# A GNN attention and FFN kernel: one flat step order per engine, fc2 of batch 0 in the work banks, the next-layer bias of batch 0 on VectorE

## The chip, the cores and the metric

One Trainium2 chip; the same program runs on 8 cores, core e with two of the sixteen batches and with expert e's FFN weights. The time is device microseconds of the slowest core. Nothing is exchanged between cores. The kernel before has a median of 164.26 us over 3 runs (164.2 to 164.73).

## The reference

Per batch of 512 tokens by 256 features, in float32:

```python
x = x + gnn(layernorm(x), adj)       # 4 heads of 64; scores masked by adj, softmax over 512, times v, times Wo, + bo
x = x + ffn(layernorm(x))
# ffn(x'):  normed = layernorm(x') * ln_g + ln_b
#           a = normed @ attn_w.T + attn_b + x'
#           h = gelu(a @ fc1_w[e].T + fc1_b[e])         256 -> 1024
#           y = h @ fc2_w[e].T + fc2_b[e]               1024 -> 256
#           return gelu(y @ next_w.T + next_b)
```

## The kernel before

Every float32 operand of a product is split into a high part (rounded to the fp32r type) and a low part (the rest), and a product is three passes: high by high, high by low, low by high. So each tile that PE makes in PSUM is read twice: ScalarE (ACT) copies the high part out, VectorE (DVE) subtracts it to get the low part. GpSimd (POOL) splits the big FFN weights, turns the adjacency bytes into masks, makes reciprocal roots for the layer norms and does most softmax divisions. SyncE (SP) issues every DMA.

A step is (kind, batch, index). Per batch there are 16 softmax tiles (4 heads by 4 blocks of 128 query rows). One tile passes through: PE `scores` (L629, L630: two matmuls of 512 columns), DVE `mask` (L1009: mask, and row minimum into `shift`), ACT `exp` (L796), DVE `inv` (L1016), a `divide` (POOL L1177, or DVE L1021, or ACT L802, by the table DIVIDER), PE `turn` (L639: four 128x128 transposes into `pT_ps`), ACT `phi` (L763, `pT_hi`), DVE `plo` (L921, `pT_lo`). Four tiles make a head; then PE `values` (L653, L654: eight matmuls into `o_ps`), ACT `second` and DVE `add` (L1034) put the two halves together. After four heads: ACT `o`, a low part on POOL, PE `wo`, DVE `residual` (L1045) and `stats2`, POOL `roots2`, DVE `normn` and `normy` (L948), PE `nT` and `yT` (L537), ACT and DVE `n` (L921, `nT_lo`), PE `attn` (two times six matmuls, L520), DVE `attended`, `a`, then PE `fc1` (8 tiles), ACT `gelu` (L855, the high copy behind it), DVE `h`, PE `fc2` and `fc2b` (the two column halves, L695), ACT and DVE `y2`, PE `next` and `nextb` (L712, L715, and L724 for the bias as a matmul of 33 rows), ACT `z` (L871, gelu), DVE `result` (L1077), a store by SP.

The order on each engine is a slot loop: slot s has fixed places for scores of tile s+3, mask of tile s+2, exp of tile s, inv and divide of tile s-1, turn of tile s-3, phi and plo of tile s-4, and tables (PE_STEPS and the like) put the other steps into gaps between these places. So the softmax tiles come in one rhythm on all engines and anything else is fitted in around them. Engines meet through semaphores. Three PSUM banks (`work_ps`) serve all products but scores, turns and values, which own two, two and one. fc2 of batch 0 sums up in the two score banks and so waits for the last mask; fc2 of batch 1 sums up in the two pT banks.

The adjacency and weight DMAs all go through SP's queue in the order x, wqkv, adjacency 0, x, wqkv, wqkv, columns, w_sq, b_o, b_next, adjacency 1, then fc1 (once the qkv weights are split, L502), then fc2 (once fc1 is split). `columns` holds the small per-feature vectors; the step `shift` (PE, 8 matmuls of one column, then DVE) needs it and w_sq.

Of the kernel before, what the change touches and what calls it, by code (L numbers as in the profile page):

```python
# [23 lines left out]
P = 128  # L24
# [6 lines left out]
SLOTS = 55  # L31
# [3 lines left out]
    'pool', 'dve', 'pool', 'pool',  # L35
    'pool', 'pool', 'pool', 'pool',
    'pool', 'pool', 'pool', 'pool',
    'pool', 'pool', 'pool', 'pool',
# [4 lines left out]
)
PE_START = [('xT', 0, 0), ('xT', 0, 1), ('qk', 0, 0), ('qk', 0, 1), ('qk', 0, 2)]
PE_STEPS = {
    (0, 1): [('qk', 0, 3)],
    (2, 2): [('v', 0, 0)],
    (5, 0): [('v', 0, 1)],
    (5, 2): [('xT', 1, 0)],
    (6, 2): [('xT', 1, 1)],  # L50
    (8, 0): [('shift', 0, 0)],
    (9, 0): [('values', 0, 0)],
    (11, 0): [('qk', 1, 0), ('qk', 1, 1)],
    (13, 0): [('values', 0, 1)],
    (14, 2): [('qk', 1, 2), ('qk', 1, 3)],
    (18, 0): [('values', 0, 2)],
    (22, 0): [('values', 0, 3)],
    (22, 1): [('v', 1, 0)],
    (24, 0): [('v', 1, 1)],
    (24, 2): [('wo', 0, 0)],  # L60
    (25, 2): [('wo', 0, 1)],
    (26, 2): [('values', 1, 0)],
    (28, 2): [('values', 1, 1)],
    (29, 0): [('nT', 0, 0), ('nT', 0, 1)],
    (29, 2): [('yT', 0, 0)],
    (30, 0): [('yT', 0, 1)],
    (31, 0): [('attn', 0, 0)],
    (31, 1): [('attn', 0, 1)],
    (33, 0): [('values', 1, 2)],
# [1215 lines left out]
```

## Time and profile before

| | us |
|---|---|
| median of 3 runs | 164.26 |
| the profiled execution, its time | 164.52 |
| its span on core 3, the slowest | 162.8 |
| span of the other cores | 161.6 to 162.4 |
| PE busy in the span | 147.3 (90%) |
| DVE busy | 116.5 (72%) |
| ACT busy | 108.5 (67%) |
| POOL busy | 70.8 (43%) |
| the chain that ended last: PE, DVE, ACT | 48%, 18%, 12% of the span |

The shares are averages over stages that differ. How to read them: the 40 slices of the page show when an engine is full; the chain of waits shows which engine the end hangs on at each moment; the timeline gives the starts, and the distance from one start to the next on the same engine is what a step costs there when the engine is full (the durations overlap a little).

### The profile page before, as it was taken

How to read it: one execution, taken by the hardware profiler on the slowest of the kernel's cores; microseconds unless marked ns; L12 is line 12 of the kernel's file. 1: busy time of each engine (PE TensorE's matmuls, PEld its weight loads, DVE VectorE, ACT ScalarE, POOL GpSimd, SP SyncE). 2: the span in 40 equal slices, each digit the busy share in tenths (PEclk: the TensorE clock that was granted, in tenths of full speed). 3: DMA queues.
4: the chain of work that ended last, by engine and by line, in shares of the span. 5: the costliest groups of instructions: out<-in, count | busy, mean ns of one | idle time of the engine just before them, and what ended most of it. 6: DMA issues, size and time to landing. Idle time of an engine off the chain costs nothing.

```text
span 162.8 us, 2367 instructions; the slowest of 8 cores (161.6 to 162.8 us)
## 1 busy us (share of the span) xinstructions
PE 147.3 (90%) x752; PEld 115.3 (71%) x752; DVE 116.5 (72%) x275; ACT 108.5 (67%) x213; POOL 70.8 (43%) x85
## 2 busy tenths in 40 slices
PE   6577979999999798999786999999999999999992
PEld 2266647878867575889565778889888688788771
DVE  5666899999898998999999966616874923532122
ACT  3113989999999999998658789626055429960131
POOL 1454889777966974791753291008330000000000
PEclk9955799999999999999999999999999999999998
DMA  5797042000000062000000000000000020000003
GB/s 117 227 245 193 26 160 100 4 4 0 0 0 0 0 167 96 0 0 4 0 0 0 0 2 0 6 0 0 0 4 0 0 97 0 4 0 32 0 0 129
DMA packets 6510, 6.58 MB, mean 40 GB/s; under 512 B 481, under 2 KB 6242, under 8 KB 6498
## 3 DMA queue, kind: packets, MB, share of 16 engines
q1 hardware_dynamic: 6498, 6.43, 13.7%
q8 instruction: 6, 0.10, 0.3%
q14 instruction: 6, 0.05, 0.1%
HBM read 5.38 MB, written 1.05 MB: 40 GB/s over the span
## 4 chain that ended last, share of the span: by engine, by line
PE 48%; DVE 18%; ACT 12%; issue 7%; DMA 5%; SPq 5%; POOL 3%; DVEq 0%; POOLq 0%; ACTq 0%
PE work_ps L520 19%; PE score_ps L695 7%; PE pT_ps L695 7%; DMA bo_rows<-in_b_o 5%; DVE probs L1009 5%; ACT probs L796 4%; ACT pT_hi L763 3%; PE work_ps L712 3%; ACT qk L763 3%; PE pT_ps L639 3%; DVE pT_lo L921 2%; PE o_ps L654 2%; PE o_ps L653 2%; DVE normed L948 2%; SPq L487 2%
## 5 line engine op out<-in xcount | busy, mean ns | idle before, releaser
L1177 POOL TENSOR_TENSOR probs<-probs,inv_total 128x512 f32<-128x512 f32 x26 | 27.0, 1044 | 10.7 <-DVE inv_total L1016 10.6
L639 PE MATMUL pT_ps<-ident,probs 128*128 128x128 f32 x128 | 19.6, 275 | 4.9 <-DVE pT_lo L921 3.9
L921 DVE TENSOR_TENSOR pT_lo<-pT_ps,pT_hi 128x512 fp32r<-128x512 f32 x32 | 21.9, 684 | 2.6 <-ACT pT_hi L763 2.5
L796 ACT ACTIVATE probs<-probs,shift 128x512 f32<-128x512 f32 x32 | 22.9, 717 | 0.7 <-DVE shift L1009 0.6
L639 PEld LDWEIGHTS pT_ps<-ident,probs 128*128 128x128 f32 x128 | 14.8, 140 | 11.7 <-issue 5.0
L921 DVE TENSOR_TENSOR wqkv_split<-hid,qk 128x512 fp32r<-128x512 f32 x16 | 12.2, 766 | 14.3 <-ACT qk L763 14.3
L1009 DVE CUSTOM_DVE_ANT_0 probs<-score_ps,mask 128x512 f32<-128x512 f32 x32 | 21.6, 678 | 0.2
L763 ACT ACTIVATE pT_hi<-pT_ps 128x512 fp32r<-128x512 f32 x32 | 18.9, 592 | 2.4 <-PE pT_ps L639 2.2
L629 PE MATMUL score_ps<-qk 128*128 128x512 f32 x32 | 14.4, 451 | 2.2 <-DVE shift L1009 1.3
L855 ACT ACTIVATE hid<-work_ps,cols 128x512 f32<-128x512 f32 x16 | 11.0, 685 | 8.2 <-PE work_ps L520 7.9
L763 ACT ACTIVATE qk<-work_ps 64x512 fp32r<-64x512 f32 x24 | 14.2, 593 | 3.0 <-PE work_ps L520 2.5
L520 PE MATMUL work_ps<-xT_hi,wqkv_split 128*128 128x512 f32 (+1 forms) x40 | 14.2, 423 | 1.2 <-DVE xT_lo L921 1.2
L653 PE MATMUL o_ps<-pT_hi,v_cat 128*128 128x512 f32 x32 | 13.2, 413 | 0.0
L520 PE MATMUL work_ps<-aT_hi,fc_hi 128*128 128x512 f32 x32 | 12.8, 401 | 0.0
L1134 POOL TENSOR_TENSOR oT_lo<-o_f,oT_hi 128x512 fp32r<-128x512 f32 x4 | 5.6, 1389 | 16.5 <-ACT oT_hi L763 16.5
L654 PE MATMUL o_ps<-pT_lo,v_cat 128*128 128x512 f32 x32 | 12.7, 396 | 0.0
L520 PE MATMUL work_ps<-aT_hi,fc_lo 128*128 128x512 f32 x32 | 12.7, 396 | 0.0
L520 PE MATMUL work_ps<-aT_lo,fc_hi 128*128 128x512 f32 x32 | 12.7, 396 | 0.0
L520 PEld LDWEIGHTS work_ps<-xT_hi,wqkv_split 128*128 128x128 f32 x40 | 9.2, 251 | 3.2 <-DVE xT_lo L921 1.8
L1134 POOL TENSOR_TENSOR fc_lo<-w_raw,fc_hi 128x512 fp32r<-128x512 f32 x8 | 10.6, 1330 | 0.6
L763 ACT ACTIVATE qk<-hid 128x512 fp32r<-128x512 f32 x16 | 10.2, 635 | 0.5
L629 PEld LDWEIGHTS score_ps<-qk 128*128 128x128 f32 x32 | 6.0, 188 | 5.8 <-DVE shift L1009 3.6
(123 smaller groups left out, 365.8 us busy)
## 6 DMA issues: line engine op xcount, KB each, us to landing
w_raw<-in_w_fc SPq DMA_DIRECT2D x2, 1024.0 KB, 7.2
x_rows<-in_x SPq DMA_DIRECT2D x4, 256.0 KB, 6.4
w_raw<-in_w_qkv SPq DMA_DIRECT2D x3, 256.0 KB, 8.3
hid<-in_w_sq SPq DMA_DIRECT2D x1, 768.0 KB, 8.6
adj_words<-in_adj SPq DMA_DIRECT2D x2, 256.0 KB, 7.3
out<-mask SPq DMA_DIRECT2D x4, 128.0 KB, 1.7
out<-n_rows SPq DMA_DIRECT2D x4, 128.0 KB, 1.8
bo_rows<-in_b_o SPq DMA_DIRECT2D x1, 128.0 KB, 8.5
```

The lines of the kernel that those rows point to most:

```text
L520: last = mm(ps, lhs[a](c), rhs[b](c), start=(i == 0), stop=(i == len(passes) - 1))
L629: mm(score_ps[g % 2][:], q_stack[:, h, tile], k_stack[:, h, :], start=True, stop=False)
L639: last = nc.tensor.transpose(ps[:, c * P:(c + 1) * P], probs[:, g % RING, c * P:(c + 1) * P], ident[:])
L653: mm(o_ps[:], v_cat[:, c, h, :], pT_hi[:, head % 2, c, :], start=(c == 0), stop=False)
L654: last = mm(o_ps[:], v_cat[:, c, h, :], pT_lo[:, head % 2, c, :], start=False, stop=(c == QT - 1))
L695: last = mm(fc2_ps[b][c_out][:], w[:, j, c_out * P:(c_out + 1) * P], h[:, j, :], start=(j == 0 and i == 0), stop=(j == HC - 1 and i == 2))
L763: A(dst, src, ACT.Copy).then_inc(done, 1)
L796: A(probs[:, i, :], probs[:, i, :], ACT.Exp, bias=shift[:, i:i + 1], scale=-1.0, accum_out=total[:, i:i + 1]).then_inc(exp_done, 1)
L921: V.tensor_tensor(dst, src, f32(hi), ALU.subtract).then_inc(done, 1)
L1009: V.tensor_tensor_reduce(out=probs[:, i, :], in0=score_ps[g % 2][:], in1=mask[:, b, t, :], scale=-SCALE, scalar=3.0e38, op0=ALU.add, op1=A ...
L1134: G.tensor_tensor(dst, src, f32(hi), ALU.subtract).then_inc(done, 1)
L1177: G.tensor_tensor(probs[:, i, :], probs[:, i, :], inv_total[:, i:i + 1].broadcast_to([P, TOKENS]), ALU.mult).then_inc(probs_done["pool"], 1)
```

## The change

- **Order.** The slot loops and their tables go. Each engine has one flat tuple of steps, SP too. All 32 tiles keep their number; where they stand among the other steps differs.
- **Around the second layer norm of batch 0**, the DVE order no longer has `mask` of tiles (1,11) to (1,15), `plo` (1,6) to (1,9), `inv` (1,8) to (1,12) and `add` (1,0) ahead of `n` (0,1); on PE, `attn` (0,0) comes ahead of `scores` (1,13) to (1,15), `turn` (1,8) to (1,11) and `values` (1,1).
- **Divisions.** POOL does 31 and DVE one, in place of 26, 2 and 4 on ACT. The one on DVE is (1,13) where it was (0,1) and (1,14).
- **Next-layer bias.** In batch 0 there is no bias matmul; DVE adds the bias (`add_next_bias`) from a broadcast tile and ACT's gelu follows in SBUF. In batch 1 the bias matmul stays, now of 128 rows. The bias rows are made by two DVE memsets late, and their split (ACT and DVE `bnext`) moves behind the softmax.
- **PSUM.** fc2 of both batches takes its two accumulators from the pool of work banks; score, pT and o banks join the pool once their last tile is read (`assign_banks`).
- **h tiles.** In batch 0, h has a ring of 3 tiles high and 3 low in the dead qkv weights; `gelu` and its high copy `hhi` are steps of their own.
- **Gelu among exponentials.** ACT does `gelu` (0,0) and (0,1) between `exp` (1,13) and `exp` (1,14).
- **DMA.** b_o and a broadcast b_next go ahead of the third part of wqkv; `columns` goes behind fc1, which still waits for the split qkv weights. `shift` on PE comes after `scores` (0,2), where it was after `scores` (0,10).
- **k.** `K_BY_DMA` is empty, so both copies of k stay on ACT; they have two semaphores now.

```diff
-SLOTS = 55
-PE_STEPS = {
...
+SP_ORDER = (
+    ('x', 0, 0), ('x', 0, 1), ('wqkv', 0, 0), ('adj', 0, 0), ('x', 1, 0), ('x', 1, 1), ('wqkv', 0, 1),
+    ('small', 0, 0), ('wqkv', 0, 2), ('wsq', 0, 0), ('adj', 1, 0), ('fc1', 0, 0), ('cols', 0, 0), ('fc2', 0, 0),
...
+PE_ORDER = (
+    ('xT', 0, 0), ('xT', 0, 1), ('qk', 0, 0), ('qk', 0, 1), ('v', 0, 0), ('scores', 0, 0), ('scores', 0, 1),
+    ('qk', 0, 2), ('scores', 0, 2), ('shift', 0, 0), ('scores', 0, 3), ('scores', 0, 4), ('qk', 0, 3),
...
+    ('nT', 0, 0), ('yT', 0, 0), ('nT', 0, 1), ('turn', 1, 6), ('scores', 1, 12), ('yT', 0, 1), ('turn', 1, 7),
+    ('attn', 0, 0), ('turn', 1, 8), ('scores', 1, 13), ('attn', 0, 1), ('values', 1, 1), ('turn', 1, 9),
+    ('scores', 1, 14), ('turn', 1, 10), ('fc1', 0, 0), ('scores', 1, 15), ('fc1', 0, 1), ('turn', 1, 11),
+    ('fc1', 0, 2), ('fc1', 0, 3), ('turn', 1, 12), ('turn', 1, 13), ('values', 1, 2), ('fc1', 0, 4),
+    ('turn', 1, 14), ('turn', 1, 15), ('fc2', 0, 0), ('fc1', 0, 5), ('values', 1, 3), ('fc2b', 0, 0),
+    ('fc2b', 0, 1), ('fc1', 0, 6), ('fc2', 0, 1), ('wo', 1, 0), ('wo', 1, 1), ('fc2b', 0, 2), ('fc2', 0, 2),
...
+ACT_ORDER = (
...
+    ('a', 0, 1), ('exp', 1, 12), ('second', 1, 1), ('phi', 1, 9), ('phi', 1, 10), ('exp', 1, 13), ('gelu', 0, 0),
+    ('gelu', 0, 1), ('hhi', 0, 0), ('phi', 1, 11), ('exp', 1, 14), ('hhi', 0, 1), ('o', 1, 0), ('phi', 1, 12),
+    ('exp', 1, 15), ('phi', 1, 13), ('second', 1, 2), ('phi', 1, 14), ('phi', 1, 15), ('bnext', 0, 0),
+    ('gelu', 0, 2), ('hhi', 0, 2), ('gelu', 0, 3), ('second', 1, 3), ('o', 1, 1), ('gelu', 0, 4), ('hhi', 0, 3),
...
+DVE_ORDER = (
...
+    ('residual', 0, 1), ('plo', 1, 3), ('stats2', 0, 1), ('inv', 1, 6), ('v', 1, 1), ('normy', 0, 0),
+    ('normn', 0, 0), ('normn', 0, 1), ('plo', 1, 4), ('normy', 0, 1), ('inv', 1, 7), ('mask', 1, 10), ('n', 0, 0),
+    ('plo', 1, 5), ('n', 0, 1), ('inv', 1, 8), ('plo', 1, 6), ('inv', 1, 9), ('mask', 1, 11), ('plo', 1, 7),
...
+POOL_ORDER = (
...
+    ('divide', 0, 10), ('divide', 0, 11), ('divide', 0, 12), ('xbo', 0, 0), ('xbo', 1, 0), ('divide', 0, 13),
...
+    H_RING = 3
+    K_BY_DMA = ()
...
-        h_lo = wqkv_split[:, :].rearrange("p (j q) -> p j q", j=HC)
-        h_hi = qk
...
+        def h_hi(b, j):
+            return h_tiles[:, j % H_RING, :] if b == 0 else qk[:, j, :]
+
+        def h_lo(b, j):
+            return h_tiles[:, H_RING + j % H_RING, :] if b == 0 else h_tiles[:, j, :]
...
-        fc2_ps = [score_ps, pT_ps]
...
+            for kind, b, j in PE_ORDER:
+                if (kind, b, j) == ("scores", BATCHES - 1, TILES - 1):
+                    pool += [(bank, (masked_done, ALL)) for bank in score_ps]
+                elif (kind, b, j) == ("turn", BATCHES - 1, TILES - 1):
+                    pool += [(bank, (pT_lo_done, ALL)) for bank in pT_ps]
...
+                elif kind in ("fc2", "fc2b"):
+                    c = 0 if kind == "fc2" else 1
+                    if j == 0:
+                        held[b, c] = given["fc2", b, c] = pool.pop(0)
+                    elif j == HC - 1:
+                        pool.append((held[b, c][0], bank_read("fc2", b, c)))
...
-                mm(ps, ones_rows[:], bnext_rows[:], start=True, stop=False)
+                if b > 0:
+                    if t == 0:
+                        pe.wait_ge(bnext_lo_done, 1)
+                    mm(ps, ones_rows[:], bnext_rows[:], start=True, stop=False)
                 next_passes(b, t, 0)
...
+                if b == 0 and j >= H_RING:
+
+                    for c in range(DC):
+                        act.wait_ge(fc2_done[c], j - H_RING + 1)
...
+            def add_next_bias(b, t):
+
+                if t == 0:
+                    dve.wait_ge(bnext_in, 16)
+                dve.wait_ge(next_ready, at(QT, b, t))
+                V.tensor_tensor(z_rows[b][:, t, :], bank_of("next", b, t)[:, 0:D], bnext_all[:],
+                                ALU.add).then_inc(z_biased, 1)
```

## Rows read from the trace of the kernel before

**Rows 1.** The page, part 2: DVE's busy tenths in 40 slices of 4.07 us.

```profile
DVE  5666899999898998999999966616874923532122
```

**Rows 2.** Chain of waits, core 3: start us, us, what.

```profile
40.31 0.60 ACT pT_hi L763
...
60.91 0.61 ACT pT_hi L763
...
88.57 0.63 PE pT_ps L639 x4
89.20 2.96 PE work_ps L520 x12
92.16 0.44 PE pT_ps L639 x4
...
154.90 0.31 PE work_ps L724
...
159.42 0.24 PE work_ps L712 x2
...
160.23 0.43 DVE n_rows L1077
```

**Rows 3.** Timeline of DVE, 87 to 89 us: start, us, engine, line, operation.

```profile
87.08 0.14 DVE L1016 RECIPROCAL inv_total<-total 128x1 f32<-128x1 f32 x1
87.15 0.67 DVE L1009 CUSTOM_DVE_ANT_0 probs<-score_ps,mask 128x512 f32<-128x512 f32 x1
...
87.75 0.68 DVE L921 TENSOR_TENSOR pT_lo<-pT_ps,pT_hi 128x512 fp32r<-128x512 f32 x1
88.35 0.68 DVE L921 TENSOR_TENSOR nT_lo<-work_ps,nT_hi 128x512 fp32r<-128x512 f32 x1
```

**Rows 4.** Timeline of DVE: the bias split and the division of tile (0,1).

```profile
66.38 0.83 DVE L921 TENSOR_TENSOR bnext_rows<-bnext_f,bnext_rows 1x256 fp32r<-1x256 f32 x1
...
26.25 0.49 DVE L1021 TENSOR_SCALAR probs<-probs,inv_total 128x512 f32<-128x512 f32 x1
```

**Rows 5.** Timeline of PE, 76 to 80 us: a score, a turn and a values step.

```profile
76.40 0.39 PE L629 MATMUL score_ps<-qk 128*128 128x512 f32 x1
...
76.86 0.60 PE L639 MATMUL pT_ps<-ident,probs 128*128 128x128 f32 x4
77.22 0.48 PE L653 MATMUL o_ps<-pT_hi,v_cat 128*128 128x512 f32 x1
...
79.17 0.39 PE L629 MATMUL score_ps<-qk 128*128 128x512 f32 x1
```

**Rows 6.** Windows of core 3, 80 to 88 us: length, PE, PEld, DVE, ACT, POOL, clock, DMA.

```profile
80.00:88.00 8.00, 6.06 (x38) 4.81 (x38) 7.78 (x22) 5.78 (x14) 3.89 (x6) 1.00 0.00 0
```

**Rows 7.** Timeline, 20 to 27 us: fc1 load, its first user, the fourth score.

```profile
20.23 0.37 SPq L502 DMA_DIRECT2D w_raw<-in_w_fc  x1
...
24.48 0.47 PE L629 MATMUL score_ps<-qk 128*128 128x512 f32 x1 [0.62 <-DVE wqkv_split L921]
...
26.55 0.66 POOL L1193 CAST fc_hi<-w_raw 128x512 fp32r<-128x512 f32 x1 [0.17 <-DMA w_raw<-in_w_fc]
```

**Rows 8.** The page, part 6: the load of columns, KB and us to landing.

```profile
cols<-in_columns SPq DMA_DIRECT2D x1, 8.0 KB, 7.3
```

**Rows 9.** Windows of core 5 (columns as Rows 6), 23 to 24 us.

```profile
23.00:24.00 1.00, 1.00 (x4) 0.58 (x2) 0.97 (x3) 1.00 (x4) 1.00 (x1) 0.50 1.33 291
```

**Rows 10.** Span and mean granted clock of core 5.

```profile
core 5: 162.1 us, clock 0.979
```

**Rows 11.** Timeline of ACT, 95 to 98 us: the table load ahead of the first gelu.

```profile
95.21 0.59 ACT L763 ACTIVATE o_f<-o_ps 64x512 f32<-64x512 f32 x1 [0.59 <-PE o_ps L654]
95.82 1.28 ACT L855 ACT_TABLE_LOAD   x1
97.21 0.69 ACT L855 ACTIVATE hid<-work_ps,cols 128x512 f32<-128x512 f32 x1
```

**Rows 12.** The page, part 5: the divisions on POOL.

```profile
L1177 POOL TENSOR_TENSOR probs<-probs,inv_total 128x512 f32<-128x512 f32 x26 | 27.0, 1044 | 10.7 <-DVE inv_total L1016 10.6
```

More of the change, by code:

```diff
@@ L444, in head_rows @@
             return slice(DH * r, DH * (r + 1)), slice(DH * (1 - r), DH * (2 - r))
-        TURNS = ("xT", "qk", "v", "shift", "wo", "yT", "nT", "attn", "fc1", "next")
-        WORK = [step for step in PE_START if step[0] in TURNS]
-        for place in sorted(PE_STEPS):
-            WORK += [step for step in PE_STEPS[place] if step[0] in TURNS]
-        def bank_of(kind, b, j):
-            return work_ps[WORK.index((kind, b, j)) % WORK_BANKS]
         READ_BY = {"xT": (xT_lo_done, 2), "v": (v_lo_done, 2), "shift": (shift_made, 1),
@@ new lines, in load_x_half, with load_small, load_columns @@
+            def load_x_half(b, i):
+                half = slice(i * HALF, (i + 1) * HALF)
+                sp.dma_start(x_rows[:, b, half], x_d[b][:, half]).then_inc(x_in[b][i], 16)
+            def load_small(b, j):
+                sp.dma_start(bo_rows[:], b_o.partition_broadcast(P)).then_inc(bo_in, 16)
+                sp.dma_start(bnext_all[:], b_next[0].partition_broadcast(P)).then_inc(bnext_in, 16)
+            def load_columns(b, j):
+                sp.dma_start(cols[:], columns).then_inc(cols_in, 16)
@@ new lines, in copy_k, with store @@
+            def copy_k(b, h):
+                own, other = head_rows(h)
+                sp.wait_ge(k_hi_done, at(HEADS, b, h))
+                sp.dma_start(f32(k_stack[other, h, :]), f32(k_stack[own, h, :])).then_inc(k_copied[K_BY_DMA.index((b, h))], 16)
+            def store(b, t):
+                sp.wait_ge(out_done, at(QT, b, t))
+                sp.dma_start(out_d[b][:, t], z_rows[b][:, t]).then_inc(rows_out, 16)
+            steps = {"x": load_x_half, "wqkv": load_wqkv, "adj": load_adj, "cols": load_columns, "wsq": load_square,
+                     "small": load_small, "fc1": load_fc1, "fc2": load_fc2, "kdup": copy_k, "out": store}
@@ L510, in _ @@
+            for kind, b, j in SP_ORDER:
+                steps[kind](b, j)
             sp.wait_ge(rows_out, 16 * QT * BATCHES)
@@ L710, in next_passes @@
                     pe.wait_ge(y2_hi_done, at(DC, b, c))
[L711 to L712 removed]
+                for i, w in enumerate((wsq_hi, wsq_lo)):
+                    mm(ps, y2T_hi[:, c, tile], w[:, W_NEXT, c, :], start=(b == 0 and c == 0 and i == 0), stop=False)
                 if t == 0:
@@ L782, in k_high @@
                 own, other = head_rows(h)
+                if b > 0:
+                    act.wait_ge(scores_ready, (b - 1) * TILES + (h + 1) * QT)
                 act.wait_ge(*qk_made(b, h // 2 * 2 + 1))
-                for rows in (own, other):
-                    copy(k_stack[rows, h, :], bank_of("qk", b, h // 2 * 2 + 1)[own, :], k_hi_done)
+                copy(k_stack[own, h, :], bank_of("qk", b, h // 2 * 2 + 1)[own, :], k_hi_done)
+                if (b, h) not in K_BY_DMA:
+                    copy(k_stack[other, h, :], bank_of("qk", b, h // 2 * 2 + 1)[own, :], k_other_done)
             def v_high(b, u):
+                if b > 0 and u == 0:
+                    act.wait_ge(o_ready, HEADS * b)
                 act.wait_ge(v_ready, at(2, b, u))
@@ L1225, in _ @@
             steps = {"roots1": x_roots, "roots2": x1_roots, "xbo": add_b_o, "masks": make_masks, "o": o_lo,
-                     "wsq": square_weights_low, "fc1": fc1_split, "fc2": fc2_split}
-            def fill(s, place):
-                for kind, b, j in POOL_STEPS.get((s, place), ()):
-                    steps[kind](b, j)
-            for kind, b, j in POOL_START:
-                steps[kind](b, j)
-            for s in range(SLOTS):
-                fill(s, 0)
-                if 1 <= s <= ALL and DIVIDER[s - 1] == "pool":
-                    divide(s - 1)
-                fill(s, 1)
+                     "wsq": square_weights_low, "fc1": fc1_split, "fc2": fc2_split, "divide": divide}
+            for kind, b, j in POOL_ORDER:
+                steps[kind](b, j)
 def kernel(**inputs):
```

548 lines of the change are left out of this document (214 added, 334 removed), and 20 rows, old and new, of tables (DVE_STEPS, PE_ORDER, PE_STEPS).

## The prediction

> **What bounds the kernel now.** I read the slices first. DVE stands at 9 tenths or 8 in nearly every slice from the fifth to the 23rd, which is 16 to 94 us [rows 1], and falls off after it. Then the chain of waits says who holds the end. From 40 to 61 us it runs almost wholly on ACT (the two `pT_hi` pieces are its first and last) [rows 2], from 61 to 88.5 us on DVE, and from the `turn` at 88.57 it is PE step after PE step to 159.8 us, with only a `z` and a `result` and the last store behind it [rows 2]. So there are two halves: up to 88.5 us the per-tile work of DVE (with ACT close behind it) sets the pace, and PE has gaps (6.06 of 8 us busy between 80 and 88 us [rows 6]); after it PE is full for 71.2 us and nothing but less PE work, or an earlier start of this stretch, moves the end. The point where the one turns into the other is `attn` (0,0): DVE ends the low part of `n` (0,1), which starts at 88.35 [rows 3], and PE's twelve `attn` matmuls follow at once, in the piece that starts at 89.20 (the timeline overlaps it by 0.1) [rows 2]. From there PE needs 159.8 - 89.15 = 70.65 us.
>
> **The sum.** The span's end is the time at which DVE delivers `n` (0,1), plus all PE work that then stands from `attn` (0,0) on, plus 3.0 us of tail (162.8 - 159.8), which doesn't change: the last `next` steps keep their order, `z` and `result` of batch 1 too.
>
> *DVE ahead of `n` (0,1).* Going through both orders step by step, the new one has no step there that the old one lacks, and lacks seventeen. Costs are start-to-start distances on a full DVE [rows 3]: a mask 0.60 (87.15 to 87.75), a plo 0.60 (87.75 to 88.35), an inv 0.07 (87.08 to 87.15). Five masks 3.0, four plo 2.4, five inv 0.35, one `add` 0.60 (taken as a plo, the same kind of pass), the bias split 0.83 and the division of (0,1) 0.49 [rows 4]: 7.7 us less.
>
> *PE from `attn` (0,0) on.* What DVE leaves for later, PE has to do later too: three scores, four turns, one values. A score takes 0.46 (76.40 to 76.86), a values 1.95 (77.22 to 79.17) [rows 5], a turn 0.44 in the chain [rows 2]: 1.4 + 1.8 + 1.95 = 5.1 us more. The bias matmul of batch 0 goes, four at 0.31 (the piece at 154.90 is one of batch 1 [rows 2]): 1.2 us less. Both are full cost on the path, since PE is full there.
>
> So 7.7 - 5.1 + 1.2 = 3.8 us off, if DVE idles as much as before ahead of that point. In the old order PE reached `attn` with idle time; the new one asks PE for 5.1 us less work in 7.7 us less time, so 2.6 us of PE's gaps must close. In the last 8 us alone there were 1.94 us of gaps [rows 6], and the 16 us stretch before has some too, so it can be done, but then PE and DVE are full together and every small wait of one for the other shows. I give 0.6 us back for it; the bounds are 0 (the gaps close freely) and 2.6 (none close).
>
> **The other parts.**
> - *Divisions.* POOL gets five more at 1.04 = 5.2 us, and idled 10.6 us before its divisions, waiting for `inv` [rows 12]. Its densest place is the two `xbo` between divisions (0,12) and (0,13); the new order has three scores of batch 1 ahead of that turn, and the ring holds eight tiles. Cost 0, up to 1 us if the scores run dry. ACT loses four divisions in a half where DVE is later than ACT (after 61 us): 0.
> - *Early ACT.* From 40 to 61 us ACT is the chain. Up to `phi` (0,15) the new order takes out `k` (1,3) and the bias preparation and puts in an `exp` and a `second`: about even. A gain or loss of up to 1 us.
> - *fc2 in the work banks, ring of h.* fc2 (0,0) stood behind `values` (1,3) and stands now two steps ahead of it. PE is full there, so an earlier fc2 brings nothing by itself; it costs only if a bank or a ring place is late. I followed `fc2b` (0,0) and `fc1` (0,6), which need the gelus of (0,2) and (0,3): each has about 1 us in hand. 0, up to 2 us.
> - *Bias on DVE.* Four additions of 128x256, late, where DVE is at 1 to 5 tenths [rows 1]: hidden behind PE. The only steps behind them are `z` and `result` of batch 0, whose stores are early; 0. If that cover went, four at about 0.4.
> - *Wider bias rows, b_next broadcast, h split into two steps, two semaphores for k*: no instruction more on a full engine; 0 each.
> - *Two more table loads.* Gelus (0,0) and (0,1) stand between exponentials, so ACT changes tables three times where it did so once. A change held ACT from 95.80 (end of the `o_f` copy) to 97.21 [rows 11], 1.4 us; two more are 2.8 us, in the stretch where PE has fc1 tiles ready and DVE is behind. I take 0 for them, with up to 2.8.
>
> That ACT bound has a page beside it. The trace shows 1.28 us for the load and 0.1 us around it [rows 11], no long drain. The Trainium skill, "ScalarE: Activation LUTs", section "What ACT_TABLE_LOAD costs", puts a switch at about 2.66 us with its drain; by an estimate from that page two more would be 5.3 us and use up the slack of the gelus, and its advice to finish one table set before the next speaks against this order. The row decides here, since it is this kernel's own switch.
>
> **The start** is the least certain part. Old: the fourth score ran at 24.48 [rows 7]. New: on PE `shift` stands in front of it and needs `columns`, which SP issues behind fc1, and fc1 waits for the third split of wqkv. That split is now two DVE steps earlier, so I put fc1's issue at 16 to 17 us in place of 20.23 [rows 7]. fc1 took 26.4 - 20.2 = 6.2 us to land [rows 7], so `columns` lands at 23 to 24.5, the eight one-column matmuls take 1 us at most, and the fourth score comes at 24 to 25.5: about where it was. Behind `shift` on PE all scores and turns are queued, and DVE and ACT with them, but by then DVE has already done `v` (0,0) and `q` (0,2), which came later before. Even: 0, from -1 to +1 us.
> PE stands idle for 2 to 3 us in that wait, and the clock may fall to 1.2 GHz for a few us. Core 5 shows that case: idle through 19 to 20.5 us, clock 0.50 at 23 to 24 us [rows 9], and its span is 162.1, no longer than the others [rows 10]. So I take 0, up to 1 us.
>
> **Total.** Profiled execution 164.52 - 3.8 + 0.6 = 161.3; the median of the runs lies 0.26 below the profiled one: 161.0 us.
>
> **Rivals.**
> 1. *The gaps don't close.* PE and DVE wait for each other in turn, the 2.6 us stay as idle time, and only the bias matmuls are saved: 164.26 - 1.2 = 163.1, or with half of it closed 161.8. For it: many edges between DVE and PE have nearly equal length in the new order. Against: 1.94 us of gaps in 8 us [rows 6], and deeper queues of scores.
> 2. *ACT's tables.* The two switches fall on the path between `phi` (1,11) and `gelu` (0,3): 161.0 + 2.8 = 163.8. For: no other work of ACT can pass them. Against: PE holds fc1 (0,2) to (0,4) and two values to do meanwhile, some 8 us.
> 3. *`columns` comes late (slower).* The load had 7.3 us to landing even without 1 MB in front of it [rows 8]. If the split of wqkv is not earlier, fc1 is issued at 20.2 as before, `columns` behind it lands at 20.6 + 6.2 + 1 to 2 = 28 to 29, and the fourth score starts at about 29.5 in place of 24.48 [rows 7]: 5 us of everything, against 3.3 gained, 166.0. It decides from about 27.5 us for the landing of `columns`.
> 4. *The start helps too.* The high parts of x no longer stand behind wqkv's second part on ACT, so the first qk products can end some 1 us earlier and ACT's stretch with them; with little idle time after it the end is 161.0 - 2.2 = 158.8.
> 5. *The new order doesn't take effect* (another engine sets the pace throughout, so that DVE's list is not what counts): 164.3.
>
> **How the numbers follow.** A measurement of this kernel can tell about 0.3% (0.5 us) from no change. Forecast 161.0 (159.7 to 162.5): 0.45. Rival 1: 0.15 at 162.5 to 163.3. Rival 2: 0.10, half faster, half no change. Rival 3: 0.12. Rival 4: 0.14. Rival 5: 0.04. Faster 0.45 + 0.15 + 0.05 + 0.14 = 0.79; same 0.05 + 0.03 = 0.08; slower 0.12 + 0.01 = 0.13. The range leaves out most of rival 3 and the lowest of rival 4: 158.2 to 164.6.
>
> **What would show each step.** Right: PE dense from about 82 us on; `attn` (0,0) at 81 to 83 us; 75 us from it to PE's last matmul; the chain of waits on DVE until then. `shift` on PE at 23 to 24.5 and `turn` (0,0) by 27. Three table loads after the first, with no PE idle time behind them. Four L724-like bias matmuls fewer. Wrong: `attn` (0,0) later than 84 us with PE gaps before it (rival 1); a wait of PE for gelu or `pT_lo` around 93 to 106 us (rival 2); PE idle past 27 us behind `shift` (rival 3); PE waits for a bank in the second half, which I have priced at nothing.

## The result, and the profile after

The changed kernel takes 167.34 us (median of 4 runs, 166.72 to 167.63), the kernel before beside it 164.5 us: ratio 1.0165, 95% interval 1.0123 to 1.0207. It is slower by 1.7%; the forecast was 161.0, in a range of 158.2 to 164.6, so the sign was wrong too. Every ratio compares fast executions alone, with the kernel before timed in the same session (medians take in all executions, and only the profile of d_best1 is of a slow one). The kernel before has medians from 164.0 to 164.5 in those sessions, so runs are best compared with each other by their ratios; 1% is 1.6 us.

The page of the changed kernel, part 2: busy tenths and the granted clock in 40 slices of 4.14 us.

```profile
PE   7568769799999998689699999999959999999992
DVE  6585995799999789989996976826875526127543
PEclk9956995999999999999959999999995999999999
```

DVE is as full as before to about 90 us [rows 1]. New is the last line. Behind the first 17 us, where the kernel before has such slices too, the clock is at half in three slices more, at about 25, 83 and 124 us, and each stands behind a slice in which PE has gaps. The mean clock is 0.947 to 0.967 on the eight cores, which span 163.3 to 165.7 us; core 1, read below:

```profile
core 1: 165.7 us, clock 0.948
```

Next the chain of waits at the start, core 1. It answers to [rows 7]: fc1 is issued at 16.74 in place of 20.23 (L432), `columns` right behind it lands at 23.6, `shift` follows.

```profile
16.74 0.37 SPq L432
...
17.15 6.45 DMA cols<-in_columns
...
23.73 1.02 PE work_ps L555 x8
```

The point where the halves meet, as DVE and PE have it. It answers to [rows 3] and to the `attn` piece of [rows 2]: 84.94 against 88.35, and 87.14 against 89.2. The last line is PE's last matmul.

```profile
84.94 0.68 DVE L879 TENSOR_TENSOR nT_lo<-work_ps,nT_hi 128x512 fp32r<-128x512 f32 x1
```

```profile
87.14 0.48 PE L463 MATMUL work_ps<-nT_hi,wsq_hi 128*128 128x512 f32 x1
...
162.43 0.28 PE L662 MATMUL score_ps<-wsq_hi,xT_lo 128*128 128x256 f32 x1
```

The distance from the first of these starts to the last, 75.3 us here, is called the late stretch below. It is the most exact measure in this case: 75.2 to 75.3 on all eight cores of the change, 70.4 on all eight of the kernel before.

The windows of core 1: length, then busy us (and instructions) of PE, PEld, DVE, ACT, POOL, the granted clock and DMA.

```profile
24.00:28.00 4.00, 4.00 (x17) 3.31 (x17) 3.16 (x9) 2.23 (x5) 3.35 (x4) 0.70 0.02 4
28.00:32.00 4.00, 3.14 (x18) 2.44 (x17) 2.13 (x9) 2.71 (x6) 1.22 (x2) 0.87 0.00 0
80.00:84.00 4.00, 2.48 (x15) 1.54 (x14) 4.00 (x9) 1.51 (x3) 3.30 (x4) 0.96 0.01 3
84.00:88.00 4.00, 4.00 (x19) 3.56 (x18) 3.02 (x8) 1.95 (x4) 2.38 (x3) 0.62 0.77 179
120.00:124.00 4.00, 2.27 (x11) 1.54 (x10) 3.07 (x7) 0.19 (x1) 3.02 (x4) 1.00 0.00 0
124.00:128.00 4.00, 4.00 (x16) 3.20 (x15) 2.51 (x5) 2.00 (x4) 0.00 (x0) 0.58 0.02 4
```

Three times PE idles and then works at a lower mean clock. If a stretch at mean clock c does c of its work, 24 to 32 costs 1.2 + 0.5 us of PE time, 80 to 88 costs 1.7, 124 to 128 costs 1.7: 5.1 us. That is an upper estimate, as PE is not full in all of these windows. In the windows of the kernel before one core of eight falls under 0.9 after 20 us (core 5 [rows 9]); in the change six do between 20 and 36 us, seven between 80 and 92, all eight between 116 and 132.

The stall at 120 to 124, on DVE, on POOL and on PE:

```profile
119.65 0.73 DVE L906 TENSOR_SCALAR n_rows<-x_rows,moments,rstd 128x256 f32<-128x256 f32 x2
121.31 2.02 DVE L906 TENSOR_SCALAR n_rows<-x_rows,moments,rstd 128x256 f32<-128x256 f32 x2 [0.93 <-POOL rstd L1100]
```

```profile
121.24 0.60 POOL L1166 CAST fc_hi<-w_raw 128x512 fp32r<-128x512 f32 x1
121.92 1.26 POOL L1087 TENSOR_TENSOR fc_lo<-w_raw,fc_hi 128x512 fp32r<-128x512 f32 x1
```

```profile
122.05 0.33 PE L481 MATMUL work_ps<-ident,n_rows 128*128 128x128 f32 x1 [0.72 <-DVE n_rows L906]
123.39 0.33 PE L481 MATMUL work_ps<-ident,n_rows 128*128 128x128 f32 x1 [1.01 <-DVE n_rows L906]
```

These are two pairs of the same instruction, for rows 0 and 1 and for rows 2 and 3. The first takes 0.73 us, the second 2.02, while POOL splits the last quarter of fc2. The change had moved that split from ahead of `roots2` of batch 1 to behind it, a move that neither the list of changes nor the prediction mentions. DVE's pair ends at 123.33, POOL's split at 123.18.

### The profile page after: what moved, and what is told of

Its sections match the earlier page's. It is cut to its first block, busy times and chain, and to the rows that moved or that the text cites. A ratio compares the mean times of both kernels' runs of the same rounds, so it can differ in the third digit from the quotient of the medians.

```text
span 165.7 us, 2387 instructions; the slowest of 8 cores (163.3 to 165.7 us)
## 1 busy us (share of the span) xinstructions
PE 146.1 (88%) x748; PEld 117.8 (71%) x748; DVE 118.9 (72%) x280; ACT 106.1 (64%) x208; POOL 75.0 (45%) x89
## 4 chain that ended last, share of the span: by engine, by line
PE 50%; POOL 17%; DVE 10%; DMA 8%; issue 5%; SPq 4%; ACT 4%; DVEq 0%; POOLq 0%
PE work_ps L463 12%; POOL probs L1131 7%; PE work_ps L642 6%; PE pT_ps L588 5%; DMA w_raw<-in_w_qkv 5%; DMA cols<-in_columns 4%; PE score_ps L463 3%; PE pT_ps L463 3%; PE pT_ps L642 3%; POOL x_rows L1114 3%; PE score_ps L642 2%; PE o_ps L603 2%; PE o_ps L602 2%; PE work_ps L481 2%; POOL mask L1124 2%
## 5 line engine op out<-in xcount | busy, mean ns | idle before, releaser
L1131 POOL TENSOR_TENSOR probs<-probs,inv_total 128x512 f32<-128x512 f32 x31 | 32.2, 1050 | 20.9 <-DVE inv_total L976 20.9
L588 PEld LDWEIGHTS pT_ps<-ident,probs 128*128 128x128 f32 x128 | 16.2, 149 | 8.2 <-POOL probs L1131 3.5
L879 DVE TENSOR_TENSOR wqkv_split<-hid,qk 128x512 fp32r<-128x512 f32 x8 | 5.3, 684 | 8.7 <-ACT qk L696 8.7
L1094 POOL TENSOR_SCALAR var_eps<-moments 128x2 f32<-128x2 f32 x8 | 2.2, 278 | 19.2 <-DVE moments L892 15.4
L642 PE MATMUL work_ps<-wqkv_split,fc_hi 128*128 128x512 f32 x24 | 8.7, 416 | 0.0
L463 PE MATMUL work_ps<-xT_lo,wqkv_split 128*128 128x512 f32 (+1 forms) x20 | 8.3, 417 | 0.0
L996 DVE TENSOR_TENSOR o_f<-o_ps,o_f 64x512 f32<-64x512 f32 x8 | 5.5, 682 | 3.4 <-ACT o_f L696 3.3
L602 PEld LDWEIGHTS o_ps<-pT_hi,v_cat 128*128 128x128 f32 x32 | 6.0, 188 | 2.4 <-DVE v_cat L879 0.8
L696 ACT ACTIVATE wqkv_split<-w_raw 128x512 fp32r<-128x512 f32 x3 | 1.9, 627 | 8.9 <-DMA w_raw<-in_w_qkv 8.9
```

The costliest lines, as they stand in the source:

```text
L463: last = mm(ps, lhs[a](c), rhs[b](c), start=(i == 0), stop=(i == len(passes) - 1))
L588: last = nc.tensor.transpose(ps[:, c * P:(c + 1) * P], probs[:, g % RING, c * P:(c + 1) * P], ident[:])
L602: mm(o_ps[:], v_cat[:, c, h, :], pT_hi[:, head % 2, c, :], start=(c == 0), stop=False)
L642: last = mm(ps[:], w[:, j, c_out * P:(c_out + 1) * P], h(b, j), start=(j == 0 and i == 0), stop=(j == HC - 1 and i == 2))
L696: A(dst, src, ACT.Copy).then_inc(done, 1)
L879: V.tensor_tensor(dst, src, f32(hi), ALU.subtract).then_inc(done, 1)
```

## The experiments

Theory A: the order does what was forecast, and is overtaken by the stall beside POOL's split and by falls of the clock behind PE's gaps. Theory B: the order itself is worse, by the late `columns` at the start or by POOL, which the chain names for 17% of the span (POOL is busy for all of the 13 us from 43 to 56: masks of batch 1, divisions, two `xbo`). The diffs below show the moved steps alone, with lines shortened and rewrapped.

**Run a_fc2part.** POOL's split goes back to where it was.

```diff
-    ('divide', 1, 15), ('fc2', 0, 2), ('roots2', 1, 0), ('roots2', 1, 1), ('fc2', 0, 3),
+    ('divide', 1, 15), ('fc2', 0, 2), ('fc2', 0, 3), ('roots2', 1, 0), ('roots2', 1, 1),
```

> The changed kernel with one POOL step moved: the last part of fc2's weight split goes ahead of the two reciprocal-root steps of batch 1, as in the kernel before. Theory A (three PE stalls, each followed by a fall of the granted clock, cost the time): the stall at 121 to 123.4 us comes from n_rows on DVE taking 2.02 us beside POOL's weight split in place of 0.73; with POOL idle there the stall shrinks by about 1.3 us and the clock stays at 1.00 through 120 to 128: 167.3 falls to 164.5 to 166. Theory B (POOL is the bound in the first half, nothing else matters): 167.3, no change beyond 0.3.

Measured 163.93 us (10 runs), ratio 0.9994 (0.9956 to 1.0032). Against the 1.0165 of the change that is 1.7%, 2.8 us, by one step; the time is 0.6 below the expected range. The late stretch says the same: 72.4 us on all eight cores in place of 75.3, 2.9 less. Spans and clocks of its cores, then `attn` (0,0) and the last matmul of core 0, on which the clock stayed at 1.00 as long as PE had work:

```profile
core 0: 158.5 us, clock 0.999
...
core 3: 161.7 us, clock 0.977
```

```profile
82.84 0.47 PE L463 MATMUL work_ps<-nT_hi,wsq_hi 128*128 128x512 f32 x1
...
155.25 0.28 PE L662 MATMUL score_ps<-wsq_hi,xT_lo 128*128 128x256 f32 x1
```

Core 0 is the kernel that was forecast: `attn` (0,0) at 82.8 and a span of 158.5. Cores 2 and 3 run the same instructions and end 3 us later. The eight cores price a fall of the clock ahead of `attn` (0,0): the three without one from 16 us on (0, 1, 5) start it at 82.84 to 83.00, core 4 with one at 24 to 28 us at 84.27, cores 2 and 6 with one more at 80 to 88 at 85.56 and 85.61. That is 1.3 to 1.4 us for each.

**Runs a_shift, a_poolearly, a_three.** Theory B's two places, and all three edits at once. In a_shift, DVE's `shift` moves as well, behind `mask` (0,12).

```diff
-    ('qk', 0, 2), ('scores', 0, 2), ('shift', 0, 0), ('scores', 0, 3),
+    ('qk', 0, 2), ('scores', 0, 2), ('scores', 0, 3),
...
-    ('scores', 0, 10), ('xT', 1, 1), ('scores', 0, 11),
+    ('scores', 0, 10), ('xT', 1, 1), ('shift', 0, 0), ('scores', 0, 11),
```

> The changed kernel with the shift step moved later on PE (behind the second x transpose of batch 1) and on DVE (behind mask 0,12), so that PE doesn't wait for the columns. Theory A: the fourth score comes at about 22.5 to 23 in place of 24.6, the clock does not fall at 25 to 29 us, and the first half ends some 1 to 2.5 us earlier: 165 to 166.5. Theory B: POOL's chain from 34 us on sets the pace and eats it: 167.3 less 0.5 at most.

Measured 169.75 us, ratio 1.0315 (1.0253 to 1.0377): slower than the change. The wait only moved. `shift` takes a work bank, and the bank that is next there comes free with `xT_lo` of DVE (PE, core 1):

```profile
37.77 1.05 PE L553 MATMUL work_ps<-cols,hid 128*128 128x1 f32 x8 [1.84 <-DVE xT_lo L877]
```

Behind it the clock falls on seven cores between 36 and 48 us, where no core of the change had fallen.

```diff
-    ('masks', 0, 0), ('fc1', 0, 0),
+    ('masks', 0, 0), ('xbo', 0, 0), ('masks', 1, 0), ('fc1', 0, 0),
```

> The changed kernel with POOL's masks of batch 1 and the bias addition of batch 0 moved into the time in which POOL waits for fc1 (17.8 to 23.5 us), out of the divisions at 43 to 56 us. Theory B: the POOL chain from 43 us on gets 5.1 us shorter, DVE and ACT follow, the layer norm of batch 0 comes 2 to 4 us earlier: 163.5 to 165.5. Theory A: the stalls after the start remain; 166 to 167.3.

Measured 168.56 us, ratio 1.0243 (1.0147 to 1.0339): no gain, and with that interval not clearly a loss either. Its core 3, without a fall behind 16 us, shows why: there POOL is busy 9.03 of the 13 us from 43 to 56 in place of 13.00, and `attn` (0,0) starts at 83.74, no sooner than on core 0 of a_fc2part. So POOL's dense stretch wasn't the bound by itself, though the chain passes through it.

> All three moves together. If both theories hold a share the gains add: 161 to 163.5, faster than the kernel before (164.5). If it stays at 165 or more, the loss is somewhere else, in the order of DVE and PE itself.

Measured 170.43 us, ratio 1.0332 (1.0246 to 1.0418). Its core 0 ends at 160.5 us and its core 1 at 168.2, a clock of 0.50 standing in the windows of core 1: the gains don't add, the slowest core decides. Its late stretch is 72.4 on all cores, as in a_fc2part; what it loses lies ahead of `attn` (0,0).

**Run b_fc2late.** The step's place alone, in the kernel before.

```diff
-    (36, 0): [('fc2', 0, 3)],
...
-    (49, 1): [('roots2', 1, 1)],
+    (49, 1): [('roots2', 1, 1), ('fc2', 0, 3)],
```

> The kernel before with one POOL step moved: the split of the last quarter of fc2 stands behind the two root steps of batch 1, as the change has it, and nothing else of the change is done. Theory 1 (this one step is what turned the gain into a loss: it holds rstd and lengthens the normalisations that it runs beside, TensorE stands still ahead of nT(1,0), and its clock falls behind that): 165.5 to 167.5, with an idle stretch of TensorE of about 1.7 us at 118 to 122 and a granted clock under 0.9 in the four microseconds behind it on most cores. Theory 2 (the step only hurts in the company of the other moves, since in the kernel before it has slack): within 0.5 us of the kernel before.

Measured 170.93 us, ratio 1.0403 (1.0336 to 1.047). It costs more there, since PE has a direct use of the quarter (core 4):

```profile
120.13 0.80 PE L694 MATMUL score_ps<-qk,fc_hi 128*128 128x512 f32 x1 [4.33 <-POOL fc_lo L1133]
```

```profile
118.20 2.03 DVE L947 TENSOR_SCALAR normed<-x_rows,moments,rstd 128x256 f32<-128x256 f32 x2 [0.60 <-POOL rstd L1146]
```

So this run doesn't measure the stall of the change by itself; it repeats its sign, a pair of 2.03 us beside the split.

**Run d_waitn.** The split stays late, but waits until `n` is written.

```diff
             def fc2_high(i):
+                if i == W_PARTS - 1:
+                    pool.wait_ge(n_done, at(QT, 1, QT - 1))
```

> The change with one wait more: POOL begins the split of fc2's last quarter, which stays behind the roots of batch 1, only when VectorE has written all of n of batch 1. Theory 1 (the split does harm by nothing but running beside the normalisations, whose VectorE instruction ends only when POOL's ends): the pair for rows 2 and 3 takes 0.73 to 0.75 us instead of 2.02, TensorE's waits ahead of nT(1,0) fall from 1.7 to about 0.5 us, no clock under 0.9 follows, and the time is that of the kernel with the split moved ahead of the roots, 163.4 to 164.5. Theory 2 (the place in POOL's order matters for another reason: rstd, or a later user of the quarter): the time stays at 166.5 or more, and a wait for fc_lo shows on TensorE.

Measured 165.61 us (4 runs), ratio 1.0085 (1.0053 to 1.0116): half of the gain. The late stretch is 73.3 to 73.5, 1.0 longer than in a_fc2part. DVE of core 7, and the four normalisations behind the pair on core 0 of a_fc2part, where POOL is idle:

```profile
117.02 0.73 DVE L906 TENSOR_SCALAR n_rows<-x_rows,moments,rstd 128x256 f32<-128x256 f32 x2 [0.93 <-POOL rstd L1100]
117.67 2.72 DVE L906 TENSOR_SCALAR normed<-x_rows,moments,rstd 128x256 f32<-128x256 f32 x4
```

```profile
117.58 1.38 DVE L906 TENSOR_SCALAR normed<-x_rows,moments,rstd 128x256 f32<-128x256 f32 x4
```

The pair is 0.73 again, and the 1.3 us turned up at the next instructions that ran beside the split (2.72 - 1.38), delaying `yT` instead. No core's clock fell at 116 to 132. The time lies between the two that were expected: the mechanism is theory 1's, but its cost was in part only moved.

**Run c_warm.** The change with its stalls, but PE kept at work in them.

```diff
+                        if t >= 2 and (b == 0 or src is n_rows):
+                            for _ in range(5):
+                                nc.tensor.transpose(ps[:, t * P:(t + 1) * P], ident[:], ident[:])
                         pe.wait_ge(rows_done, at(QT, b, t))
```

> The change as it is, with dead transposes of the identity put where TensorE stands and waits: five ahead of each of the last two transposes of nT(0,0), nT(1,0) and yT(0,0), written into the quarter of the bank that the awaited transpose then overwrites. The order and all waits stay. Theory 1 (about half of what the stalls cost is the clock's fall behind them): the waits for n_rows stay as long as they were, no core shows a granted clock under 0.95 in 80 to 88 and 120 to 128, 164 to 165.5. Theory 2 (the clock falls whatever TensorE does there, or costs nothing since VectorE is behind): 167 to 168, the dead work being on top.

Measured 164.59 us (10 runs), ratio 1.0025 (0.9991 to 1.0059): 1.4%, 2.3 us, off the change by adding work. DVE's pair, the ends of the late stretch and the windows of its slowest core, core 0:

```profile
119.57 2.03 DVE L909 TENSOR_SCALAR n_rows<-x_rows,moments,rstd 128x256 f32<-128x256 f32 x2 [0.93 <-POOL rstd L1103]
```

```profile
85.48 0.47 PE L463 MATMUL work_ps<-nT_hi,wsq_hi 128*128 128x512 f32 x1
...
159.16 0.28 PE L665 MATMUL score_ps<-wsq_hi,xT_lo 128*128 128x256 f32 x1
```

```profile
80.00:88.00 8.00, 7.77 (x58) 6.87 (x57) 7.91 (x19) 5.01 (x10) 5.25 (x6) 1.00 0.46 127
120.00:128.00 8.00, 7.35 (x42) 5.97 (x41) 5.89 (x11) 4.29 (x8) 1.38 (x2) 1.00 0.00 0
```

The stall is as long as it was; the clock stays at 1.00 behind it, on all cores. This separates the fall from the stall: the late stretch is 73.7 on all eight cores, so of the 2.9 us that it had grown by, the stall is 1.3 (73.7 - 72.4) and the fall behind it 1.6 (75.3 - 73.7). The cores of a_shift repeat it without any dead work: 73.7 on the three that didn't fall there, 75.2 on the five that did.

**Runs c_cols and c_fc1pool**, both on top of a_fc2part.

```diff
-    ('small', 0, 0), ('wqkv', 0, 2), ('wsq', 0, 0), ('adj', 1, 0), ('fc1', 0, 0), ('cols', 0, 0),
+    ('small', 0, 0), ('wqkv', 0, 2), ('cols', 0, 0), ('wsq', 0, 0), ('adj', 1, 0), ('fc1', 0, 0),
```

> The change with the split of fc2's last quarter back ahead of the roots of batch 1, and the columns' load issued ahead of the square weights' instead of behind fc1's, whose issue waits for the third part of wqkv. Theory 1 (the wait of the shift's matmuls for the columns, 1.4 to 2.7 us long, is what the fall of the clock at 24 to 36 comes behind, and it costs the slowest core up to 3 us): the wait is gone, no core is under 0.9 at 24 to 36, the slowest core's span falls from 161.7 to 159.5 or less, 161.5 to 163 by the clockless ratio. Theory 2 (the engines have that much slack at the start, DVE is the bound until 60 us): within 0.7 us of the same kernel without this edit, 163.9.

Measured 164.77 us, ratio 0.998 (0.9936 to 1.0024), against 0.9994 (0.9956 to 1.0032) without the edit: no gain that can be told. On its core 3, without a fall from 20 us to PE's last matmul, `attn` (0,0) starts at 82.66, 0.2 sooner than on core 0 of a_fc2part; that is all that the wait for `columns` costs where the clock holds. With `columns` early the clock still falls on two cores at 20 to 36 and on four at 80 to 92.

```diff
-    ('divide', 1, 2), ('divide', 1, 3), ('wsq', 0, 2), ('o', 0, 1), ('fc1', 0, 2), ('divide', 1, 4),
+    ('fc1', 0, 2), ('divide', 1, 2), ('divide', 1, 3), ('wsq', 0, 2), ('o', 0, 1), ('divide', 1, 4), ('fc1', 0, 3),
     ('divide', 1, 5), ('roots2', 0, 0), ('roots2', 0, 1),
-    ('divide', 1, 6), ('fc1', 0, 3), ('divide', 1, 7),
+    ('divide', 1, 6), ('divide', 1, 7),
```

> The change with the split of fc2's last quarter back ahead of the roots of batch 1, and on POOL the third quarter of fc1 ahead of divide(1,2), where POOL stands idle for 2.49 us, and the fourth ahead of divide(1,5), where it is idle for 1.47 us. Theory 1 (the two steps lie on the chain to the first normalisation of batch 0: the third delays the divisions, the fourth runs beside the normalisations, whose pairs take 1.74 and 1.15 us there against 0.73 alone): the pairs take 0.73, the first attn of batch 0 starts 1.0 to 1.8 us sooner, 162.2 to 163.2. Theory 2 (the path there is TensorE's and VectorE's own work, and the pair's length is no matter): 163.5 to 164.2.

Measured 162.79 us (10 runs), ratio 0.991 (0.9872 to 0.9948): 0.9% faster than the kernel before. Its DVE and POOL, core 4, at the first normalisations:

```profile
80.33 1.45 DVE L906 TENSOR_SCALAR n_rows<-x_rows,moments,rstd 128x256 f32<-128x256 f32 x2 [0.28 <-POOL rstd L1100]
```

```profile
80.27 1.04 POOL L1131 TENSOR_TENSOR probs<-probs,inv_total 128x512 f32<-128x512 f32 x1
```

The second pair is short now (0.72 at 82.31); the first stands beside a division and takes 1.45 us, 0.7 too long: a division of 1.04 us is enough. The forecast of the time held, that of the step in part: `attn` (0,0) starts at 81.99 on core 2, the core without a fall, 0.85 sooner than on core 0 of a_fc2part and not 1.0 to 1.8. What helps the slowest cores is that none falls at 80 to 92 any more, where two of a_fc2part did; at 20 to 36 six still do.

**Run d_bias128.** The kernel before with 128-row bias tiles, and nothing else.

```diff
-        ones_f32 = sb("ones_f32", [LOW_ROW + 1, P])
-        ones_rows = sb("ones_rows", [LOW_ROW + 1, P], F32R)
+        ones_f32 = sb("ones_f32", [P, P])
+        ones_rows = sb("ones_rows", [P, P], F32R)
...
-        bnext_rows = sb("bnext_rows", [LOW_ROW + 1, D], F32R)
+        bnext_rows = sb("bnext_rows", [P, D], F32R)
```

> The kernel before with its three bias tiles made 128 rows high instead of 33, as the change has them for batch 1 (the rows between are zero, the ones all one): the eight bias matmuls are 128*128. Theory 1 (the 33-row form costs 0.3 us a piece at its place, the 128-row form 0.12): 1.3 to 1.6 us off the two next stages, 1.0 to 1.5 off the time, 162.7 to 163.3. Theory 2 (the difference seen in the change comes of what stands around the matmul, not of its rows): within 0.3 us of the kernel before.

Measured 160.9 us (160.84 to 161.87, 5 runs), ratio 0.9807 (0.9775 to 0.9838): 3.2 to 3.3 us, more than twice what was expected, and the fastest kernel of the study. PE, core 0, of the kernel before and of this one:

```profile
154.27 0.38 PE L724 MATMUL work_ps<-bnext_rows,ones_rows 33*128 33x256 f32 x1
154.58 0.39 PE L712 MATMUL work_ps<-wsq_hi,xT_hi 128*128 128x256 f32 x1
154.80 0.28 PE L712 MATMUL work_ps<-wsq_lo,xT_hi 128*128 128x256 f32 x1
154.92 0.28 PE L715 MATMUL work_ps<-wsq_hi,xT_lo 128*128 128x256 f32 x1
155.12 0.38 PE L724 MATMUL work_ps<-bnext_rows,ones_rows 33*128 33x256 f32 x1
```

```profile
151.70 0.28 PE L724 MATMUL work_ps<-bnext_rows,ones_rows 128*128 128x256 f32 x1
151.82 0.28 PE L712 MATMUL work_ps<-wsq_hi,xT_hi 128*128 128x256 f32 x1
...
152.06 0.28 PE L715 MATMUL work_ps<-wsq_hi,xT_lo 128*128 128x256 f32 x1
152.18 0.28 PE L724 MATMUL work_ps<-bnext_rows,ones_rows 128*128 128x256 f32 x1
```

From one bias matmul to the next four instructions later it is 0.85 us with 33 rows (154.27 to 155.12) and 0.48 with 128 (151.70 to 152.18). The excess of 0.37 us lies in three places: 0.08 ahead of the matmul, 0.19 in its own step (0.31 in place of 0.12), 0.10 in that of its successor (0.22). Eight of them are 3.0 us, and the late stretch is 67.5 on all cores in place of 70.4, 2.9 less. The added rows of the bias tile are zero, so the sums stay as they were.

**Run e_bias33.** The reverse, on a_fc2part.

```diff
-                    mm(ps, ones_rows[:], bnext_rows[:], start=True, stop=False)
+                    mm(ps, ones_rows[0:LOW_ROW + 1, :], bnext_rows[0:LOW_ROW + 1, :], start=True, stop=False)
```

> The change with the split of fc2's last quarter back ahead of the roots of batch 1, and the four bias matmuls of batch 1 over 33 rows, as the kernel before has them, instead of 128. Theory 1 (in the kernel before a 33-row matmul costs 0.38 us more than one of 128 rows, its own start and the next matmul's slower start counted, so that the bias rows, not the order, hold the gain that the change has at its end): 1.5 us more than the same kernel with 128 rows (163.9), 165.2 to 165.7, and from the first attn of batch 1 to TensorE's end 35.7 instead of 34.2 us. Theory 2 (the 33-row form costs that much only in the order of the kernel before): 163.6 to 164.3.

Measured 165.96 us (10 runs), ratio 1.0075 (1.0038 to 1.0112), 0.8% or 1.3 us over a_fc2part's 0.9994, where four times 0.37 are 1.5. The late stretch is 73.8 to 74.1 in place of 72.4, 1.4 to 1.7 more: the form costs in the new order what it costs in the old.

**Runs d_best0 and d_best1.** c_fc1pool with five dead transposes at each late wait of `nT` and `yT` of batch 0; then also ten ahead of the wait for `columns` and eight ahead of scores (0,3).

```diff
+                for _ in range(10):
+                    nc.tensor.transpose(o_ps[:, 0:P], ident[:], ident[:])
                 pe.wait_ge(cols_in, 16)
```

> The change with the two moves on POOL's order that paid (fc2's last quarter ahead of the roots of batch 1, fc1's third and fourth quarters in POOL's idle stretches ahead of the divisions (1,2) and (1,5)) and with five dead transposes of the identity ahead of each of the last two transposes of nT(0,0) and yT(0,0). Theory 1 (falls of the clock at 80 to 88 are what is left after the start): no core under 0.95 from 36 us on, 162.0 to 162.8. Theory 2 (with the moves on POOL no core falls there any more, so the dead work adds 0.3 to 0.5 us to all): 163.0 to 163.4.

> The same, and ten dead transposes ahead of the wait for the columns in the shift step and eight ahead of scores(0,3), in the output bank that no one uses yet. Theory 1 (the slowest core is the one whose clock falls behind the shift at 24 to 30 us, which costs it about 1.5 us): hardly a core under 0.9 from 24 us on, spans within 158 to 160 on all cores, 161.0 to 162.0. Theory 2 (the fall there comes behind the stretch at 12 to 20, where TensorE waits for weights, or VectorE hides it): as the kernel without these, within 0.4 us.

Measured 162.85 (ratio 0.9927, 0.9899 to 0.9954) and 163.23 us (0.991, 0.9881 to 0.9938). Neither can be told from c_fc1pool. In the profiled run of d_best1 seven of eight cores keep their clock from 20 us to PE's last matmul and end at 159.1 to 160.2; the eighth falls and ends at 162.9. In that one execution the fall at the start is rarer than in c_fc1pool's (one core at 20 to 36 in place of six), but one core is enough to set the time. What triggers it there stays open.

## Why the prediction was wrong, by its own steps

**DVE ahead of `n` (0,1), with the coupling: right in kind, sized too high.** Without a fall `attn` (0,0) starts at 82.84, inside the forecast 81 to 83; in the change itself at 87.14. But the forecast started from 89.15, the slowest core of the kernel before, whose median over eight cores is 88.3. From there the gain is 5.4 us, where 7.7 - 0.6 = 7.1 was said. DVE left out the seventeen steps, yet from 0 to the start of that low part it is busy 72.00 of 82.00 us (core 0 of a_fc2part) against 77.95 of 87.10 (core 2 of the kernel before): 6.0 us less work and 0.85 more idle time. Part of the rest is again DVE beside POOL: the sixteen normalisations in these windows take 8.2 us in place of 6.6, and c_fc1pool gets 0.85 back by moving two of POOL's splits. Nor is the chain DVE's until then: on that core it lies on POOL from 38 to 54 us.

**"Clock may fall ... I take 0, up to 1 us": this step failed.** It rested on one core of the kernel before [rows 9, 10], whose fall DVE and ACT covered: its `attn` (0,0) starts at 88.36, at the median. In the new order the same fall is not covered: it costs 1.3 to 1.4 us by the cores of a_fc2part. PE's idle stretch was moved next to work that DVE waits for. On core 1 of the change DVE is busy 5.3 of the 8 us from 24 to 32, and `turn` (0,0), forecast by 27, starts at 28.17. The fall was also priced once, where there are three places: 1.3 to 1.4 us at each of the first two, by those same cores, and 1.6 at the third, by the late stretch. Dead work in two of them gave back 2.3 us (c_warm).

**POOL's queue: a term was missing.** The prediction followed fc2 on PE and priced waits for banks and ring places at nothing. The step that mattered was on POOL: the split of the last quarter, moved past `roots2` of batch 1. It makes DVE's pair 1.3 us longer on the path to `nT` (1,0), PE idles 1.7 us in that window and its clock falls behind it. The late stretch grows by 1.3 for the stall and 1.6 for the fall, and the time by 2.8 (a_fc2part).

**Bias of batch 0, "four at 0.31: 1.2 us less": right in kind, mis-sized.** And "wider bias rows ... 0 each" was wrong. The shape of eight matmuls is worth 2.9 us by the late stretch and 3.2 to 3.3 by the time; the four of batch 0 go altogether for another 4 x 0.12 = 0.5. So 3.4 us, where 1.2 was forecast.

**"PE from `attn` (0,0) on": 5.1 us more: right.** The late stretch is 72.4 in a_fc2part, which has four bias matmuls fewer (0.5) than d_bias128 with its 67.5: 5.4 us more work. The change's 75.3 us look like the forecast 75 and are not: they are 72.4 + 1.3 + 1.6.

**Start, tables, divisions: as forecast.** `shift` ran at 23.73 (23 to 24.5 was said). Three table loads stand at 95.79, 99.37 and 106.95 on core 1, 1.28 us each, and PE is busy for all of the 16 us from 92 to 108. POOL's fuller queue cost nothing that a_poolearly could get back.

**The rivals.** Rival 3 had the right sign and nearly the right time (166.0) for a reason that didn't occur: `columns` landed on time. The one that came true was not among them.

The sum over one core without a fall: before 162.1 (median of its eight cores); bias 3.4 less; `attn` earlier by 88.3 - 82.84 = 5.4 less; PE work behind it 5.4 more: 158.7, and 158.5 was measured. So what the order gains ahead of `attn` goes back behind it. The forecast had 3.2 us off and such a core shows 3.6, but that is luck: the order was to bring 7.1 - 5.1 = 2.0 us and brought about none, the bias was to bring 1.2 and brought 3.4. This is the lesson of d_bias128, whose cores end at 158.0 to 160.2: nearly all that the change gains on such a core is the bias tiles' shape. From 158.5 to the changed kernel's 165.7: `attn` (0,0) is 4.3 us later and the late stretch 2.9 longer. The 2.9 are accounted for; of the 4.3 the two falls are 2.7 by the cores of a_fc2part and 3.4 by the windows above, and 0.9 to 1.6 is not assigned.

## What to carry to other kernels

When a step is moved, look at what runs beside it, not only at what waits for it: here an instruction of POOL beside a normalisation on DVE cost DVE 0.7 to 1.3 us. Where a new order gives PE new idle stretches, price the granted clock behind each of them on the slowest of the cores, since one core in eight is enough to set the time. Compare cores of one execution with each other: those with and without a fall give its price. And before an order is rebuilt to save microseconds, time the odd-shaped instruction in it from neighbour to neighbour: here three declarations gave more than the whole reordering.

## What the runs showed of the hardware

**DVE and POOL.** A normalisation of 128x256 (one SBUF tile in, one out, two per-row scalars) takes 0.41 us, and up to 1.42 beside an instruction of POOL, here the group of such instructions on core 1 of the changed kernel (duration in ns: least, median, most):

```profile
L906 DVE TENSOR_SCALAR n_rows<-x_rows,moments,rstd x8: 406/546/1420, 78.7 to 121.9; 128x256 f32<-128x256 f32 x8
```

The lengthened one ends about when POOL's instruction does, whether that is a split (1.26 us) or a division (1.04). The low parts on DVE that read PSUM stay at 0.68 throughout. The Trainium skill, "SBUF — State Buffer", section "Who interferes with whom", has DVE and GpSimd share one port pair under an exclusive lock for a whole instruction; the traces agree, with 0.7 to 1.3 us for each meeting.

**Rows of a matmul.** 33 rows in place of 128, at equal columns and among matmuls of 128 rows, cost 0.37 us more, half of it outside the matmul's own step. The weight loads (PEld, core 0) of the kernel before and of d_bias128 show where:

```profile
154.26 0.18 PEld L724 LDWEIGHTS work_ps<-bnext_rows,ones_rows 33*128 33x128 f32 x1 [0.35 <-issue]
154.58 0.19 PEld L712 LDWEIGHTS work_ps<-wsq_hi,xT_hi 128*128 128x128 f32 x1
```

```profile
151.47 0.19 PEld L724 LDWEIGHTS work_ps<-bnext_rows,ones_rows 128*128 128x128 f32 x1
151.70 0.19 PEld L712 LDWEIGHTS work_ps<-wsq_hi,xT_hi 128*128 128x128 f32 x1
```

With 128 rows a load runs under the matmul ahead of it (151.70 for the matmul at 151.82). With 33 rows neither the load of that matmul nor the next one's does: they start with their own matmuls, at 154.27 and 154.58.

**The clock.** With the same waits, cores of one run fell or didn't: in a_fc2part PE waits 1.8 us in all between 72 and 84 us on cores 0, 1, 2 and 6 alike (0.8 for `normed`, 0.7 for `n_rows`, 0.3 for `v_cat`); cores 0 and 1 stay at 1.00 behind it, cores 2 and 6 show 0.75 and 0.71 at 80 to 84. These two had also fallen at 24 to 28 (0.57 and 0.62). The kernel before idles 1.94 us at 80 to 88 [rows 6] and didn't fall on any core. What decides is not settled; that transposes of the identity in the idle stretch kept it from falling on all eight cores, where seven and eight had fallen, is (c_warm).
